# A GRU step's state scan over pairs in place of triples

## The edit

The state's scan runs over two entries for each unit, with factors 0 and u and addends n and z h, so that v becomes n, then u n + z h. VectorE works out z h as (1 - u) * h in one operation of its own, behind the scans of n's argument and ahead of the state's scans. ScalarE's copy of the old state is gone, and so is the constant -1 among the factors.

```diff
         h_init = sb("h_init", [P, BW])
 
 
-        factors = sb("factors", [P, BW, 3])
-        addends = sb("addends", [P, BW, 3])
-        states = sb("states", [P, BW, 3])
+
+        factors = sb("factors", [P, BW, 2])
+        addends = sb("addends", [P, BW, 2])
+        states = sb("states", [P, BW, 2])
         hT = sb("hT", [P, HALVES, RING, B])
         biases = sb("biases", [P, 2, GATES, BW])
         gate_bias = sb("gate_bias", [P, GATES, BW])
...
         s_r = sem("s_r")
         s_u = sem("s_u")
         s_n = sem("s_n")
+        s_kept = sem("s_kept")
         s_npre = sem("s_npre")
         s_h = sem("s_h")
         s_hT = sem("s_hT")
...
                     seed_y((s // GROUP + 1) % 2)
                 if peeled(t, T - 1):
                     seed_y(LAST % 2)
-                if known_below(t, 1):
-                    act.wait_ge(s_h0, 16)
-                    old = h_init[:, :]
-                else:
-                    act.wait_ge(s_h, HALVES * t)
-                    old = states[:, :, 2]
-                act.activation(addends[:, :, ::2], old.rearrange("p (e k) -> p e k", k=1).to_broadcast([P, BW, 2]),
-                               ACT.Copy)
                 if seeds:
                     act.wait_ge(s_inputs, t + 2)
                     if not known_below(t, 1):
...
                 if seeds:
                     seed_n(s + 1)
                 act.wait_ge(s_zp, t + 1)
-                act.activation(factors[:, :, 2], ps_z[s % 2], ACT.Sigmoid, scale=-1.0).then_inc(s_u, 1)
+                act.activation(factors[:, :, 1], ps_z[s % 2], ACT.Sigmoid, scale=-1.0).then_inc(s_u, 1)
                 for c in range(HALVES):
                     act.wait_ge(s_npre, HALVES * t + c + 1)
-                    act.activation(addends[:, c * HW:(c + 1) * HW, 1], n_pre[:, c * HW:(c + 1) * HW, 1],
+                    act.activation(addends[:, c * HW:(c + 1) * HW, 0], n_pre[:, c * HW:(c + 1) * HW, 1],
                                    ACT.Tanh).then_inc(s_n, 1)
                 if known_below(t, 1):
 
...
                 for c, half in enumerate(halves):
                     dve.tensor_tensor_scan(*(a[:, half, :].rearrange("p e k -> p (e k)") for a in (n_pre, r)),
                                            ps_rh[s % 2][:, c * BW:(c + 1) * BW], 0.0, ALU.mult, ALU.add).then_inc(s_npre, 1)
+
+                dve.wait_ge(s_u, t + 1)
+                dve.scalar_tensor_tensor(addends[:, :, 1], factors[:, :, 1], 1.0,
+                                         h_init[:, :] if known_below(t, 1) else states[:, :, 1],
+                                         ALU.subtract, ALU.mult, reverse0=True).then_inc(s_kept, 1)
                 for c, half in enumerate(halves):
                     dve.wait_ge(s_n, HALVES * t + c + 1)
-                    triples = [a[:, half, :].rearrange("p e k -> p (e k)") for a in (states, factors, addends)]
-                    dve.tensor_tensor_scan(*triples, 0.0, ALU.mult, ALU.add).then_inc(s_h, 1)
+                    if c == 0:
+                        dve.wait_ge(s_kept, t + 1)
+                    pairs = [a[:, half, :].rearrange("p e k -> p (e k)") for a in (states, factors, addends)]
+                    dve.tensor_tensor_scan(*pairs, 0.0, ALU.mult, ALU.add).then_inc(s_h, 1)
                 for c, half in enumerate(halves):
                     dve.wait_ge(s_h, HALVES * t + c + 1)
-                    dve.transpose(hT[:, c, (s + 1) % RING, :], states[:, half, 2]).then_inc(s_hT, 1)
+                    dve.transpose(hT[:, c, (s + 1) % RING, :], states[:, half, 1]).then_inc(s_hT, 1)
                 if not peeled(t, T - 2, T - 1):
                     take_inputs(t + 2, s)
                 if s % GROUP == 0 and not known_below(t, RING):
...
             dve.memset(zeros[:, :], 0.0).then_inc(s_const, 1)
             dve.memset(ones[:, :], 1.0).then_inc(s_const, 1)
             dve.memset(factors[:, :, 0], 0.0).then_inc(s_const, 1)
-            dve.memset(factors[:, :, 1], -1.0).then_inc(s_const, 1)
             dve.memset(r[:, :, 0], 0.0).then_inc(s_const, 1)
 
             dve.wait_ge(s_bias, 16)
```

## The program it belongs to

```python
def cell(h, x):
    gi = x @ W_ih + b_ih
    gh = h @ W_hh + b_hh
    r = sigmoid(i_r + h_r)
    z = sigmoid(i_z + h_z)
    n = tanh(i_n + r * h_n)
    h_new = (1.0 - z) * n + z * h
    return h_new, h_new
# hs: the 32 states;  w_ste: weights rounded to -scale, 0, scale
out = x + einsum('bsi,oi->bso', hs, w_ste) + bias
```

## Where the time went without the edit

| | |
|---|---|
| time, median of 3 runs | 91.97 us (91.62 to 92.55) |
| span of the profiled execution (no time of its own is listed for it) | 90.4 us |
| busy: PE, PEld, DVE, ACT | 63.1, 46.6, 58.8, 57.0 us |
| chain that ended last: DVE, ACT, issue, DMA, PE | 36%, 34%, 11%, 7%, 6% |
| state scans L429, x64 | 19.5 us busy, 346 ns each |
| ScalarE's copies of the state L253, x31 | 9.8 us busy, 316 ns each |
| granted TensorE clock | 9 tenths or more of full speed in all slices |

### Profiler output for the unedited kernel

How to read it: one execution, slowest core, us unless ns; L and a number is a source line. 1 busy time by engine, 2 the same in 40 slices (tenths; PEclk the granted TensorE clock), 3 DMA queues, 4 the chain that set the end, 5 groups by cost and what they waited for, 6 DMA issues and landing times.

```text
span 90.4 us, 4649 instructions
## 1 busy us (share of the span) xinstructions
PE 63.1 (70%) x1858; PEld 46.6 (52%) x1858; DVE 58.8 (65%) x256; ACT 57.0 (63%) x268; POOL 0.2 (0%) x4
## 2 busy tenths in 40 slices
PE   4966398767777677777776777777777777777540
PEld 3222485545555555555554555555555555555520
DVE  2001476999966686668777686668666766686770
ACT  6000477677776866676667776767777776877620
POOL 0000000000000000000000000000000000000000
PEclk9999999999999999999999999999999999999999
DMA  1989500400041004100320014001300030002112
GB/s 34 279 243 321 208 9 0 123 0 4 11 113 39 0 0 121 60 7 0 96 86 4 0 58 116 0 0 52 120 3 11 18 93 13 0 7 68 55 58 58
DMA packets 5119, 5.62 MB, mean 62 GB/s; under 512 B 1040, under 2 KB 4336, under 8 KB 5104
## 3 DMA queue, kind: packets, MB, share of 16 engines
q1 hardware_dynamic: 5104, 5.41, 20.0%
HBM read 4.36 MB, written 1.05 MB: 60 GB/s over the span
## 4 chain that ended last, share of the span: by engine, by line
DVE 36%; ACT 34%; issue 11%; DMA 7%; PE 6%; SPq 1%; DVEq 0%; ACTq 0%
DVE states L429 17%; DVE inputs L406 11%; ACT addends L269 9%; DMA biases<-gate_biases 7%; ACT factors L266 7%; ACT ps_z L224 6%; ACT r L262 5%; ACT ps_rh L227 5%; PE ps_rh L294 3%; DVE hT L432 3%; ACT ps_rh L231 3%; PE ps_in L294 1%; DVE n_pre L424 1%; DVE wt L461 1%; SPq L176 1%
## 5 line engine op out<-in xcount | busy, mean ns | idle before, releaser
L294 PE MATMUL ps_rh<-wh,hT 128*32 128x128 f32 x512 | 21.1, 283 | 21.8 <-DVE hT L432 19.7
L294 PEld LDWEIGHTS ps_rh<-wh,hT 128*32 128x32 f32 x512 | 12.5, 110 | 30.7 <-DVE hT L432 25.9
L294 PE MATMUL ps_in<-wi,x_in 128*32 128x192 f32 x496 | 27.5, 339 | 0.9 <-DMA wi<-w_ih 0.9
L424 DVE TENSOR_TENSOR_SCAN n_pre<-r,ps_rh 128x64 f32<-128x64 f32 x64 | 14.9, 274 | 16.4 <-ACT r L262 16.4
L429 DVE TENSOR_TENSOR_SCAN states<-factors,addends 128x96 f32<-128x96 f32 x64 | 19.5, 346 | 4.4
L253 ACT ACTIVATE addends<-states 128x128 f32<-128x128 f32 x31 | 9.8, 316 | 12.5 <-DVE states L429 12.5
L294 PEld LDWEIGHTS ps_in<-wi,x_in 128*32 128x32 f32 x496 | 14.2, 113 | 4.5 <-issue 1.4
L269 ACT ACTIVATE addends<-n_pre 128x32 f32<-128x32 f32 x64 | 13.6, 246 | 0.7
L294 PE MATMUL ps_z<-wh_z,hT 128*32 128x64 f32 x512 | 13.3, 222 | 0.0
L331 PE MATMUL ps_y<-wt,hT 128*32 128x128 f32 x248 | 12.1, 273 | 0.0
L227 ACT ACTIVATE ps_rh<-inputs 128x64 f32<-128x64 f32 x32 | 7.0, 217 | 7.6 <-DVE inputs L406 7.6
(11 more groups left out here) (40 smaller groups left out, 20.1 us busy)
## 6 DMA issues: line engine op xcount, KB each, us to landing
x_in<-xT SPq DMA_DIRECT2D x8, 128.0 KB, 2.4
x_res<-x_rows SPq DMA_DIRECT2D x8, 128.0 KB, 2.1
y_rows<-y SPq DMA_DIRECT2D x7, 128.0 KB
wi<-w_ih SPq DMA_DIRECT2D x2, 384.0 KB, 4.0
wh<-w_hh SPq DMA_DIRECT2D x2, 256.0 KB, 6.1
wh_z<-w_hz SPq DMA_DIRECT2D x1, 256.0 KB, 6.3
wt<-w_out SPq DMA_DIRECT2D x1, 256.0 KB, 6.5
biases<-gate_biases SPq DMA_DIRECT2D x1, 192.0 KB
```

The source lines that it names most:

```text
L294: done = pe.matmul(bank[j * B:(j + 1) * B, :], stationary, w[:, j, c0:c1], start=start, stop=stop, tile_position=(0, j * B), skip_group_ch ...
L424: dve.tensor_tensor_scan(*(a[:, half, :].rearrange("p e k -> p (e k)") for a in (n_pre, r)), ps_rh[s % 2][:, c * BW:(c + 1) * BW], 0.0, AL ...
```

## Forecast, written ahead of the run

No engine is saturated; a chain of 32 steps through VectorE, TensorE and ScalarE binds. Scans save 0.14 us a step, the operation costs 0.07, so 0.07 us earlier; over 32 steps 2.1 us, 91.97 to 89.9, range 88.5 to 91.8.

## On the chip

The kernel now needs 0.94% less time.

| | before | changed |
|---|---|---|
| time, median of 20 runs each | 92.1 us (91.49 to 93.19) | 91.31 us (90.75 to 92.13) |
| ratio, 95% interval | | 0.9906 (0.988 to 0.9931) |
| span of the profiled execution | 90.4 us | 89.5 us |
| busy: DVE, ACT | 58.8, 57.0 us | 58.0, 45.9 us |
| chain that ended last: DVE, ACT | 36%, 34% | 53%, 16% |

The kernel is faster by 0.9%, less than half of what was forecast. The page's groups after, to be held against the earlier trace rows: two scans of 64 now stand where one of 64 and one of 96 stood, and the operation for z h takes 200 ns.

A forecast was written before the change was run, and what follows sets the result against it.

The forecast's parts named there:

- its 0.07 us in each of 32 steps: Net gain forecast per loop step: the last state comes at 51.47, 0.07 us earlier, and transposes, input sum and seeds follow.
- The gain of the shorter scans: VectorE's two state scans, one behind the other: 0.47 us with 64 elements against 0.61 us before, 0.14 us less.
- ScalarE's copy gives nothing: Removing ScalarE's state copy was to gain nothing, since ScalarE idles 0.24 us behind it until VectorE's input sum releases the seeds.
- The price of the operation: VectorE's added z h operation, estimated 0.23 us, partly hidden in 0.13 us of idle time; 0.07 us was to stay.
- the hand-over from the operation to the state scan: On VectorE, the first state scan was to wait for the z h operation's end plus some 0.04 us for the semaphore.
- the terms in the sum: First n_pre scan to first state scan: issue 0.40 us behind, operation 0.23 us, semaphore 0.04 us; start 51.00 for 50.93.
- the 0.60 reckoned from the kernel before: Earlier trace: first n_pre scan starts at 50.33, state scans at 50.93, once tanh's first half is done.
- The strongest way to a slower time: Operation doesn't overlap the scans' drain, takes 0.3 us with hand-over; state 0.03 us later per step, time 93; slower 0.11.

## Review

### Why the prediction was right in its mechanism and wrong in its size

The change makes the kernel 0.9% faster (91.31 us against 92.1, ratio 0.9906, 0.988 to 0.9931; in a repeat 90.96 against 91.99) because two scans of 64 elements take 0.47 us where two of 96 took 0.61, and because only a part of that is eaten by the new operation for z h on the same engine. The prediction gave this mechanism and 89.9 us, 2.1 us less than before (its 0.07 us in each of 32 steps make 2.2); measured are 0.8 to 1.0 us.

**The gain of the shorter scans: right.** It was put at 0.14 us in each of 32 steps, 4.5 us. With the operation for z h left out, and its addend a constant 0, the kernel took 87.54 us, 4.45 us less than before.

**ScalarE's copy gives nothing: right.** It is 9.8 us of ScalarE's busy time. The kernel before without it took 92.08 us, 0.9994 of before: ScalarE waits for VectorE's input sum all the same, only longer (1.05 us in place of 0.24).

**The price of the operation: the step that failed.** The prediction put the hand-over from the operation to the state scan at 0.04 us and the price of the operation at 0.07 us a step, 2.2 us in all. Measured it is 3.4 us (90.96 us for the changed kernel less 87.54 without the operation), and it has two parts.

- In each step the first state scan starts 0.69 us behind the first n_pre scan; without the operation it is 0.59, so 0.10 us are lost. Of the terms in the sum, the operation was ready to issue a little earlier than reckoned (0.38 us for 0.40) and was shorter (0.20 for 0.23), but the hand-over took 0.10 us in place of 0.04: 0.69 us in place of 0.67. Without the operation the scan starts 0.01 us earlier than the 0.60 reckoned from the kernel before. The 0.04 us would fit a hand-over with one semaphore: from the second state scan to its transpose it takes 0.03 us. But the first state scan waits for two semaphores, tanh's and that of the operation, and the second wait is an instruction of its own on VectorE's queue, behind the operation's end. The Trainium skill says in "Perfetto Trace Analysis", section "Identifying Dependency Chains", that instructions waiting on several engines may have such instructions inserted ahead of them; the trace agrees, with 0.02 us for it and another 0.07 us in the gaps before and behind it. With the two waits in the other order the hand-over fell to 0.07 us where step numbers are constants (no further, since tanh ends only 0.03 us ahead of the operation), but rose to 0.13 us in the loop, where it brought register instructions of 40 and 46 ns behind the same wait; the time was 90.76 us, no clear difference. So a regular step became 0.05 us shorter (2.37 to 2.32 us), not 0.07: over the 31 distances between 32 steps that is 1.5 us.
- One step of the loop's first pass takes 0.36 us more and one of the second 0.12, 0.48 us together; the prediction had no such term. VectorE idles there, and nothing that it waits for in the profile ends at that time. With 16 more instructions ahead of the loop, in time that VectorE has free, the two long steps came one step earlier, with 48 four steps earlier, at the same sizes. So it is the place in VectorE's program that decides, and the changed program has such a place in its chain; without the operation for z h, no step of the loop was long. Behind each such idle time of the first pass, and behind the extra one that came after the loop with 48 more instructions, a transfer of 8 KB on the DMA queue for instructions starts 0.7 to 0.9 us later, so the loading of code is the likely cause; no run shows it.

The two parts sum to the measured price: 31 times 0.09 to 0.10 us, and 0.48 us, is 3.3 to 3.6 us. The net is then 1.5 us less 0.48 us, 1.0 us, against 0.8 and 1.0 measured. The net in the changed kernel's second trace agrees as well: 1.5 us from the regular steps less 0.48 us, and 0.13 us that the kernel before lost in its trace at its 16th step (ScalarE, 0.34 us of "issue"; here, too, an 8 KB transfer of instructions starts 0.9 us behind it, at 49.38 us), give 1.2 us; the distance from the transposes of the first step to those of the last fell from 73.93 to 72.70 us. The span fell by 0.9 us only, since the first step ended 0.27 us later in that trace (13.21 us from the start against 12.94).

**The strongest way to a slower time** (the operation doesn't overlap the drain of the scans ahead) did not come: it issues at 50.45 while the n_pre scans run until 50.53.

### What to carry to other kernels

An operation put into a chain on the same engine costs its issue, its own time and a hand-over to whoever waits for it; here the hand-over was half of the operation's own time (0.10 us to 0.20), so take it from the trace, and count the semaphores that the waiting instruction has: the wait for the second was an instruction of its own in the gap, and with one semaphore a hand-over took 0.03 us. A gain of some hundredths of a microsecond a step can lose a third to two odd steps (0.48 of 1.5 us here), so list the length of every step, not of one. And before busy time is counted as a gain, see what its engine waits for behind it: 9.8 us of copies were worth nothing.

### What the runs showed of the hardware

- A stall that belongs to the place of an instruction in VectorE's program: 0.36 us when the loop's body is run for the first time, 0.12 us in the second pass, moved by one step by 16 small instructions, with a transfer of 8 KB on the instruction queue 0.7 to 0.9 us behind each of the longer ones. The Trainium skill's "Runtime: NRT & Kernel Launch", section "Terms", has an engine's instruction memory refilled in blocks; the transfers fit that, but no run here shows that they are the cause.
- ScalarE's writes got faster with a closer stride in their output. With one fp32 in every 12 bytes the sigmoid of 128x64 took 256 ns and tanh of 128x32 246 ns; with one in every 8 bytes 224 and 234 ns. The kernel before without its copy, with the 12 bytes kept, shows 254 and 248 ns, so the stride does it and not the copy. The Trainium skill's "SBUF — State Buffer", section "Door 1: The DMA port swizzle", has cachelines of 16 bytes that want two hits each for full bandwidth; these runs agree as far as they go (one fp32 in every 8 bytes is two in a line, one in every 12 bytes is fewer). In the changed kernel this lay off the path, behind the operation for z h.
- A scan of 32 elements more takes 67 to 72 ns more (346 ns for 96; 279 and 274 for 64).
